# Attention scores in three passes over four 32-row tiles of TensorE, with operands copied inside SBUF

## The chip, the cores and the metric

The kernel runs as one program on all 8 NeuronCores of one Trainium2 chip (two dies of four cores). The time is the device time of the slowest core in microseconds. Each core has TensorE (matrix products, with weight loads recorded apart), VectorE, ScalarE, GpSimd (POOL) and SyncE (SP), which only issues DMAs here. The engines run their own instruction streams in order and meet through semaphores.

## The reference, cut to what matters

The input `x` is 2048 tokens of 128 features. The block is an attention followed by a gated feed-forward, each behind a normalisation that is scaled and shifted by vectors made from a conditioning vector:

```
mod = silu(c) @ wmod                      # six vectors: sa, ca, ga, sb, cb, gb
h   = layernorm(x) * (1 + ca) + sa
v   = log_map(h)                          # clip to +-8, square sums, roots, arccosh
q, k, vv = v @ Wq.T, v @ Wk.T, v @ Wv.T   # 16 heads of 8 features
g   = metric(h)                           # two small tanh layers
sc  = (q * g) @ k.T / sqrt(8)             # per head, 2048 x 2048
out = softmax(sc) @ vv                    # per head
x   = x + ga * project(0.1 * out @ Wo.T)  # clip to +-8 and one square root per token
h   = layernorm(x) * (1 + cb) + sb
x   = x + gb * ((silu(h @ wg.T) * (h @ wu.T)) @ wd.T)
```

The score contraction is over only 8 features per head. Float32 accuracy is kept by splitting q and k into three bfloat16 parts each, whose nine products are summed.

## The kernel before, in words

Each core takes 256 of the 2048 queries and all keys. Its own tokens come first in `x_tm`. Keys are handled in four blocks (`NB`) of 512 tokens, heads in four groups (`NG`) of four (`GH`), and a block's tokens in four tiles of 128 (`TPB`). `ORDER` (L51) lists the 64 steps (block, group, tile). One step is the scores of 128 keys by 256 queries for four heads, one exponential over 128 x 1024 numbers, and four products with the values.

**Operands.** A head's score is one matmul over a contraction of 128 rows: 72 rows hold the nine pairs of parts times eight features (`SHIFT_ROW` = 72), the next rows of `K_op` hold ones and row 72 of `Q_op` holds a negative shift that keeps the exponential in range. To lay the parts out so, VectorE and ScalarE write them into `q_parts` and `k_parts`, SP stores them to DRAM (`store_q`, `store_k`, L263 and L272), waits for the stores, and loads them back in threefold copies (`load_q` L275, `load_k` L266). `pad_k` (L257) fills the rows from 72 on with ones, 896 KB a block. The shift is a bound from the norms of q and k, computed after the first keys, and is put into `Q_op` by the DMA of L304.

**The order on SP** is written out by hand (L284 to L320): pad, stores of q and k as the parts come, q for group 0, k for group 0, shift, q for the rest, k for the other groups, the feed-forward weights, and then block by block pad, three stores, a wait for them, four loads.

**The order on TensorE** is `attend` (L589). It goes in pairs of steps: inserts of this pair if there are any, two calls of `score` (L544, matmuls in L563), then the two `product`s (L567, matmuls in L576) of the pair before. The products are float32 and use four 32-column tiles, one head each. They accumulate in PSUM banks 6 and 7 over the whole loop. Scores, and inserts too, go round three slots of two banks each (`TURNS`, `slot_of`, `claim`): whoever takes a slot waits until its last user's result is read. Each score step signals for itself, and `product` waits for the exponential of its own step. The inserts for blocks 1 to 3 are the transposes of `sp_tm` (L508, pairs 2, 10, 18) and `project` (L582, pairs 3, 11, 19), which makes the keys (L586) and values (L515).

**ScalarE** in the loop does the 64 exponentials (L428) and, ahead of the steps of `LOG_AT`, a small logarithm (L403) that the next block's features need.

**VectorE** runs the feature chain of the next block beside the loop: `centre` (L700), `normalise` (L705), `clip` (L708), `square` (L711), `cosh` (L717), then `distance` and `to_log` around two powers on POOL (L347), `factor`, the copy of the transposes (L869), the copy of the keys (L871), `keep_values` (L769) into `V_op`, and the three key parts (L874, L759, L878, L763). Everything is in the order of that list.

**Ahead of the loop** TensorE fills its waits with matmuls on ones (`keep_warm`, L453), 6 + 8 + 6 of them behind the gates' product, the last six behind a wait for the stores of k. L598 then sets banks 6 and 7 to zero. The first score waits for the shift, the q and k loads and the value copy.

**The tail** (L610 on TensorE, L904 on VectorE) copies banks 6 and 7 out (L909), lets TensorE place numerators and denominators of all heads (L614), takes the reciprocal (L912, L914), multiplies (L917), projects with Wo in 32-column tiles (`by_columns`, L444 to L448), clips (L924), and goes on through the second normalisation and the feed-forward. A flag at the end decides whether the whole attention is repeated with exact shifts; with these inputs it is not.

## Time and profile before

| what | value |
|---|---|
| median of 3 runs | 128.38 us (128.08 to 130.49) |
| profiled execution | 129.56 us, span of its slowest core (core 4) 127.7 us |
| spans of the cores 0 to 7 | 122.4, 123.3, 124.6, 124.5, 127.7, 124.3, 126.5, 125.1 us |
| mean granted TensorE clock, cores 0 to 7 | 0.984, 0.979, 0.980, 0.969, 0.957, 0.970, 0.970, 0.979 |
| TensorE matmul | 108.5 us busy, 85% of the span, 1053 instructions |
| ScalarE | 74.8 us, 59% |
| VectorE | 66.8 us, 52% |
| POOL | 19.9 us, 16% |
| DMA | 13.74 MB in 9829 packets, mean 108 GB/s |

The span goes from the first to the last instruction of a core; the profiled execution's own time adds what lies around it (1.9 us). A granted clock of 1.00 is TensorE's upper level of 2.4 GHz, 0.50 the lower one of 1.2 GHz. Matmuls overlap, so the mean length of one is not what one costs; the distance between the starts is. The stages of core 4 are: up to 33 us the first block's features, q, k and shift, 33 to 106 us the loop of 64 steps, 106 to 123 us the tail, then the output's DMA and the flag.

### The profile page before, as it was taken

Reading aid. Unit: us, or ns where it says so; the run is one execution under the profiler, and the core shown is the slowest. Engines: PE = TensorE matmul, PEld = TensorE weight load, DVE = VectorE, ACT = ScalarE, POOL = GpSimd, SP = SyncE. Lnnn points to the kernel's source line nnn. Section 1 sums busy time; section 2 is a strip of 40 time slices with the busy share of each in tenths; the row PEclk is TensorE's granted clock in tenths of the full one; section 3 lists DMA queues with packets and bytes.
Section 4 is the critical chain, followed back from the end, with each engine's and each line's share of the span. In section 5 each row is a group of like instructions: output and inputs, shape, how many; then the busy total and the mean of one; then the engine's idle time right before and its main releaser. Section 6 shows DMA issues by size and latency. Waiting matters only on the chain.

```text
span 127.7 us, 2663 instructions; the slowest of 8 cores (122.4 to 127.7 us)
## 1 busy us (share of the span) xinstructions
PE 108.5 (85%) x1053; PEld 59.9 (47%) x1055; DVE 66.8 (52%) x266; ACT 74.8 (59%) x94; POOL 19.9 (16%) x21
## 2 busy tenths in 40 slices
PE   5999679980699999699999999999999996685930
PEld 1345245530446665356665565656555552231530
DVE  5687777886052796332696343891000202987820
ACT  4016616400386499698499996799999997001300
POOL 8433700025004003500002500000000000022000
PEclk9999977998559999999999999999999999999998
DMA  2489972447899861688632788326700000000010
GB/s 76 90 169 270 201 125 64 144 110 131 167 221 208 137 171 15 124 224 185 120 126 71 165 226 163 84 82 123 241 10 0 5 0 0 0 0 0 5 41 8
DMA packets 9829, 13.74 MB, mean 108 GB/s; under 512 B 952, under 2 KB 7880, under 8 KB 9816
## 3 DMA queue, kind: packets, MB, share of 16 engines
q1 hardware_dynamic: 9528, 13.42, 46.7%
q10 hardware_dynamic: 288, 0.13, 0.5%
q8 instruction: 9, 0.15, 0.5%
q14 instruction: 4, 0.03, 0.1%
HBM read 7.97 MB, written 1.90 MB: 77 GB/s over the span
## 4 chain that ended last, share of the span: by engine, by line
PE 67%; DMA 10%; DVE 9%; ACT 4%; POOL 3%; issue 3%; SPq 1%; DVEq 0%; ACTq 0%
PE ps L563 25%; PE ps L576 25%; DMA Q_op<-shift_bf 5%; PE ps L446 4%; DMA cols<-columns_dram 3%; PE ps L453 3%; PE ps L586 2%; PE ps L515 2%; ACT probs L428 2%; DVE rec_T L914 1%; PE ps L508 1%; DMA k_scr<-k_parts 1%; PE ps L523 1%; POOL pair_root L347 1%; POOL tail_small L367 1%
## 5 line engine op out<-in xcount | busy, mean ns | idle before, releaser
L428 ACT ACTIVATE probs<-ps 128x1024 f32<-128x1024 f32 x64 | 62.0, 1021 | 19.1 <-PE ps L563 18.2
L563 PE MATMUL ps<-Q_op,K_op 128*128 128x256 bf16 x256 | 34.9, 282 | 5.8 <-DMA Q_op<-shift_bf 4.6
L576 PE MATMUL ps<-probs,V_op 128*32 128x256 f32 x512 | 35.1, 392 | 0.2 <-ACT probs L428 0.2
L563 PEld LDWEIGHTS ps<-Q_op,K_op 128*128 128x128 bf16 x256 | 23.7, 100 | 19.2 <-issue 11.2
L453 PE MATMUL ps<-ones_bf 128*128 128x512 bf16 x73 | 19.8, 415 | 3.1 <-DVE ones_bf L670 1.5
L576 PEld LDWEIGHTS ps<-probs,V_op 128*32 128x32 f32 x512 | 13.5, 110 | 13.2 <-issue 7.2
L453 PEld LDWEIGHTS ps<-ones_bf 128*128 128x128 bf16 x75 | 7.5, 105 | 12.8 <-issue 3.1
L909 DVE COPY O_sb<-ps 128x512 f32<-128x512 f32 x2 | 1.4, 691 | 19.6 <-PE ps L576 19.6
L347 POOL TENSOR_TENSOR small<-small,half 128x4 f32<-128x4 f32 x4 | 4.0, 1008 | 40.6 <-DVE small L717 40.6
L347 POOL TENSOR_TENSOR pair_root<-pair_in,half 128x8 f32<-128x8 f32 x4 | 6.5, 1636 | 4.4 <-DVE pair_in L732 4.4
L367 POOL TENSOR_TENSOR tail_small<-tail_small,half 128x2 f32<-128x2 f32 x1 | 0.8, 802 | 40.2 <-DVE tail_small L930 40.2
L432 ACT ACTIVATE h_T<-ps,mod 128x256 f32<-128x256 f32 x1 | 0.6, 566 | 9.8 <-PE ps L629 9.8
L515 PEld LDWEIGHTS ps<-w_att_sb,vT 128*128 128x128 f32 x32 | 4.7, 209 | 2.5 <-issue 2.5
L871 DVE COPY k_f<-ps 128x512 f32<-128x512 f32 x3 | 2.1, 691 | 6.6 <-PE ps L586 6.6
L347 POOL TENSOR_TENSOR small<-small,mhalf 128x4 f32<-128x4 f32 (+1 forms) x3 | 3.7, 1218 | 9.3 <-DVE small L696 9.3
L700 DVE SCALAR_TENSOR_TENSOR h_tm<-x_tm,mv,mod 128x128 f32<-128x128 f32 x16 | 4.6, 346 | 0.3 <-ACT mod L384 0.3
L705 DVE SCALAR_TENSOR_TENSOR h_tm<-h_tm,small,mod 128x128 f32<-128x128 f32 x16 | 4.6, 344 | 0.3
L746 DVE SCALAR_TENSOR_TENSOR small<-small 128x4 f32<-128x4 f32 x4 | 0.7, 164 | 7.6 <-ACT small L403 7.6
L515 PE MATMUL ps<-w_att_sb,vT 128*128 128x128 f32 x32 | 4.5, 288 | 0.0
L508 PE MATMUL ps<-fixed_sb,sp_tm 128*128 128x128 f32 x16 | 2.8, 290 | 1.7 <-DVE sp_tm L750 1.7
L342 POOL MEMSET V_op<- 128x4352 f32 x1 | 3.7, 3724 | 0.0
L508 PEld LDWEIGHTS ps<-fixed_sb,sp_tm 128*128 128x128 f32 x16 | 1.7, 141 | 4.0 <-DVE sp_tm L750 2.4
(147 smaller groups left out, 103.3 us busy)
## 6 DMA issues: line engine op xcount, KB each, us to landing
K_op<-k_scr SPq DMA_DIRECT2D x16, 288.0 KB
K_op<-ones_bf SPq DMA_DIRECT2D x4, 896.0 KB
k_scr<-k_parts SPq DMA_DIRECT2D x12, 128.0 KB, 1.8
x_tm<-x_dram SPq DMA_DIRECT2D x4, 256.0 KB, 5.2
Q_op<-q_scr SPq DMA_DIRECT2D x3, 144.0 KB
w_att_sb<-w_att_dram SPq DMA_DIRECT2D x2, 128.0 KB, 4.2
wmod_sb<-wmod_dram SPq DMA_DIRECT2D x1, 256.0 KB, 7.8
q_scr<-q_parts SPq DMA_DIRECT2D x3, 64.0 KB
```

What stands on the lines that cost most here:

```text
L342: pool.memset(V_op[:, :, :], 1.0).then_inc(S["ones_ready"], 1)
L347: pool.tensor_tensor(dst, src, of, ALU.pow).then_inc(S["pow_out"], 1)
L428: act.activation(probs[:, j % PROBS, :], score_slot(p, j), ACT.Exp).then_inc(S["exped"], 1)
L446: ins = pe.matmul(to[CW * c:CW * (c + 1), :], weights[:, CW * c:CW * (c + 1)], moving, start=start, stop=stop, tile_position=(0, CW * c))
L453: ins = pe.matmul(to, ones_bf[:, 0:P], ones_bf[:, 0:BT], start=True, stop=True)
L508: ins = pe.transpose(to, sp_tm[:, TPB * b + t, :], ident_sb)
L515: ins = pe.matmul(to[:, P * t:P * (t + 1)], vT[:, b % 2, P * t:P * (t + 1)], wv_sb, start=True, stop=True)
L563: ins = pe.matmul(score_slot(p, j)[:, i // 2, QT * (i % 2):QT * (i % 2 + 1)], K_op[:, b, h, P * t:P * (t + 1)], Q_op[:, h, :], start=True, ...
L576: ins = pe.matmul(sums(g)[32 * i:32 * (i + 1), :], V_op[:, kt, VW * h:VW * h + 32], probs[:, j % PROBS, QT * i:QT * (i + 1)], start=False, ...
L586: pe.matmul(keys_bank(b), wk_sb, vT[:, b % 2, :], start=True, stop=True).then_inc(S["k_ps"], 1)
L700: vec.did(dve.scalar_tensor_tensor(h_tm[:, t, :], x_tm[:, t, :], mv[:, t, 0:1], ca1, ALU.subtract, ALU.mult))
L705: return dve.scalar_tensor_tensor(h_tm[:, t, :], h_tm[:, t, :], rstd[:, t:t + 1], sa, ALU.mult, ALU.add)
```

## The change

The score contraction is laid out anew, and several things follow from it.

- **Scores.** A head's operands now fill 32 rows: for each of its eight features three k parts and a row of ones (`KS` = 4). Row tile i of the array (`tile_position=(32 i, 0)`) holds head i of the group. One matmul contracts 32 rows, and three passes with three layouts of q (part n of q in the three rows of each feature) sum to the nine products. A pair of steps is 2 key tiles x 3 passes x 4 heads = 24 matmuls of 256 columns where there were 8. The shift sits in the ones row of the first feature, in pass 0.
- **Slots.** Heads 0 and 1 of both key tiles go to the first slot of the pair, heads 2 and 3 to the second. So one signal comes per pair, the scores wait for the first exponential of the pair before, and the products of a pair wait for both of its exponentials.
- **Operands.** `K_op` is 4 times smaller, `Q_op` has 3072 columns for 4096. Both are filled by copies from SBUF to SBUF, straight from `k_parts` and `q_parts`, with no DRAM between. The features are no longer permuted. The ones of `k_parts` come from a memset on POOL ahead of that of `V_op`; block 0, group 0 gets its ones by a DMA of its own.
- **Inserts.** They stand between the scores of their pair and the products of the pair before, in a bank of the slot that the next pair's scores will take. Transposes are at pairs 3, 11, 19, keys at 4, 12, 20, the values in two halves at 6 and 7, 14 and 15, 22 and 23. The next pair's scores wait for VectorE's copy out of the bank.
- **VectorE.** The copies of the values of blocks 1 and 2 move into the next block's chain, the first half behind `cosh`, the second behind `distance`; those of block 3 come after the chain. At the start the shift's first operation comes ahead of the low key part, and the value copy behind the shift.
- **Tail.** It works in two halves of heads. The first is placed ahead of the last products; the projection sums two matmuls over 64 rows. The floor and the factor of 10 are folded into the copy of banks 6 and 7. `by_columns` goes, in the feed-forward too.
- **Filler.** 6 + 8 + 8 matmuls ahead of the loop, the last eight behind a wait for the shift.

```diff
-TRANSPOSE_AT = {2: 1, 10: 2, 18: 3}
-PROJECT_AT = {3: 1, 11: 2, 19: 3}
-LOG_AT = {2: 1, 18: 2, 34: 3}
...
+TRANSPOSE_AT = {3: 1, 11: 2, 19: 3}
+KEYS_AT = {4: 1, 12: 2, 20: 3}
+VALUES_AT = {6: (1, 0), 7: (1, 1), 14: (2, 0), 15: (2, 1), 22: (3, 0), 23: (3, 1)}
+LOG_AT = {5: 1, 19: 2, 35: 3}
...
-        K_op = sb("K_op", [P, NB, H, BT], BF16)
-        Q_op = sb("Q_op", [P, H, QT], BF16)
+        K_op = sb("K_op", [P, NB, NG, BT], BF16)
+        Q_op = sb("Q_op", [P, NG, PARTS, QT], BF16)
...
+        def free_bank(pair, i):
+
+            return bank(2 * ((2 * pair - 1) % SLOTS) + i)
+
+        def pair_of(table, what):
+            return next(pair for pair in table if table[pair] == what)
+
         def transposes_bank(b):
-            return bank(slot_of(TURNS[0].index((TRANSPOSES, b))) if b else 4)
+            return free_bank(pair_of(TRANSPOSE_AT, b), 0) if b else bank(4)
 
         def keys_bank(b):
-            return bank(slot_of(TURNS[0].index((PROJECTIONS, b))))
-
-        def values_bank(b):
-            return bank(slot_of(TURNS[0].index((PROJECTIONS, b))) + 1)
-
-        M_bank = bank(7)
+            return free_bank(pair_of(KEYS_AT, b), 0)
+
+        def values_bank(b, half):
+            return free_bank(pair_of(VALUES_AT, (b, half)), 0)[:, 0:QT]
...
+            def rows_of(g):
+                return slice(RT * g, RT * (g + 1))
+
+            def load_part(g, n):
+
+                sp.dma_start(K_op[n:P:KS, 0, g, :], k_parts[rows_of(g), 0, n, :]).then_inc(K_loaded[0][g], 16)
...
+                sp.dma_start(K_op[:, b, g, :], k_parts[rows_of(g), b, :, :]).then_inc(K_loaded[b][g], 16)
+
+            def load_q(g):
+
+                for r in range(PARTS):
+                    sp.dma_start(Q_op[r:P:KS, g, :, :], q_parts[rows_of(g), :, :]).then_inc(Q_loaded[g], 16)
...
-            pad_k(0)
+            sp.dma_start(K_op[PARTS:P:KS, 0, 0, :], ones_bf[0:RT, :]).then_inc(K_loaded[0][0], 16)
             sp.wait_ge(S["Q_zero"], 1)
             sp.wait_ge(S["q_hi"], 1)
-            store_q(0)
             sp.wait_ge(S["q_mid"], 1)
-            store_q(1)
+            sp.wait_ge(S["q_low"], 1)
+            load_q(0)
             sp.wait_ge(S["k_hi"], 1)
-            store_k(0, 0)
-            sp.wait_ge(S["q_low"], 1)
-            store_q(2)
+            load_part(0, 0)
             sp.wait_ge(S["k_mid"], 1)
-            store_k(0, 1)
+            load_part(0, 1)
             sp.wait_ge(S["k_low"], 1)
-            store_k(0, 2)
-            sp.wait_ge(S["q_st"], 16 * PARTS)
-            load_q(0)
-            sp.wait_ge(k_st[0], 16 * PARTS)
-            load_k(0, 0)
+            load_part(0, 2)
             sp.wait_ge(S["shift_ready"], 1)
-            sp.dma_start(Q_op[SHIFT_ROW:SHIFT_ROW + 1, :, :], shift_bf).then_inc(S["shift_in"], 16)
-            load_q(1)
+            sp.dma_start(Q_op[PARTS:P:RT, :, 0, :], shift_bf).then_inc(S["shift_in"], 16)
+            sp.wait_ge(S["parts_ones"], 1)
             for g in range(1, NG):
+                load_q(g)
...
-                pad_k(b)
                 sp.wait_ge(S["k_hi"], b + 1)
-                store_k(b, 0)
                 sp.wait_ge(S["k_mid"], b + 1)
-                store_k(b, 1)
                 sp.wait_ge(S["k_low"], b + 1)
-                store_k(b, 2)
-                sp.wait_ge(k_st[b], 16 * PARTS)
...
+            pool.memset(k_parts[:, :, PARTS, :], 1.0).then_inc(S["parts_ones"], 1)
...
-                    act.wait_ge(S["scores"], STEPS * p + j + 1)
-                    act.activation(probs[:, j % PROBS, :], score_slot(p, j), ACT.Exp).then_inc(S["exped"], 1)
+                    act.wait_ge(S["scores"], STEPS // 2 * p + j // 2 + 1)
+                    act.activation(probs[:, j % PROBS, :], score_slot(j), ACT.Exp).then_inc(S["exped"], 1)
...
-            pe.wait_ge(k_st[0], 16 * PARTS)
-            keep_warm(6, bank(4))
-
-            def score(p, j):
-
-                b, g, t = ORDER[j]
-                if p == 0 and j == 0:
+            pe.wait_ge(S["shift_ready"], 1)
+            keep_warm(8, bank(4))
...
+                if pair:
+                    pe.wait_ge(S["exped"], STEPS * p + 2 * pair - 1)
+                if p == 0 and pair - 1 in TRANSPOSE_AT:
+                    pe.wait_ge(S["vT_dve"], TRANSPOSE_AT[pair - 1] + 1)
+                if p == 0 and pair - 1 in KEYS_AT:
+                    pe.wait_ge(S["k_kept"], KEYS_AT[pair - 1])
+                if p == 0 and pair - 1 in VALUES_AT:
+                    of, half = VALUES_AT[pair - 1]
+                    pe.wait_ge(S["v_done"], values_before(of) + half + 1)
+                for k in range(2):
+                    for n in range(PARTS):
+                        for i in range(GH):
+                            rows = slice(RT * i, RT * (i + 1))
+                            ins = pe.matmul(score_slot(2 * pair + i // 2)[:, i % 2, QT * k:QT * (k + 1)],
+                                            K_op[rows, b, g, P * (t + k):P * (t + k + 1)], Q_op[rows, g, n, :],
+                                            start=n == 0, stop=n == PARTS - 1, tile_position=(RT * i, 0))
                 ins.then_inc(S["scores"], 1)
...
+            def product(p, pair):
+
+                b, g, t = ORDER[2 * pair]
+                pe.wait_ge(S["exped"], STEPS * p + 2 * pair + 2)
                 if p == 0 and g == 0 and t == 0:
-                    pe.wait_ge(S["v_done"], b + 1)
-                for i in range(GH):
-                    h = GH * g + i
-                    ins = pe.matmul(sums(g)[32 * i:32 * (i + 1), :],
-                                    V_op[:, kt, VW * h:VW * h + 32], probs[:, j % PROBS, QT * i:QT * (i + 1)],
-                                    start=False, stop=kt == NT - 1 and g % 2 == 1, tile_position=(0, 32 * i))
...
+            def insert(pair):
+
+                if pair in TRANSPOSE_AT:
+                    transposes(TRANSPOSE_AT[pair])
+                if pair in KEYS_AT:
+                    b = KEYS_AT[pair]
+                    pe.wait_ge(S["exped"], 2 * pair)
+                    pe.wait_ge(S["vT_dve"], b + 1)
+                    pe.matmul(keys_bank(b), wk_sb, vT[:, b % 2, :], start=True, stop=True).then_inc(S["k_ps"], 1)
+                if pair in VALUES_AT:
+                    b, half = VALUES_AT[pair]
+                    pe.wait_ge(S["exped"], 2 * pair)
+                    values(b, values_bank(b, half), range(2 * half, 2 * half + 2))
+
+            def place(p, half):
+
+                pe.wait_ge(S["o_evac"], 2 * p + half + 1)
+                if half == 0:
+                    pe.wait_ge(S["exped"], STEPS * p + STEPS - 2)
+                for what, to, done in ((place_den, DEN_BANK[half], "den_placed"), (place_num, NUM_BANK[half], "num_placed")):
+                    for t in range(NQ):
+                        for g in range(2):
+                            at = P // 2 * t + 32 * g
+                            ins = pe.matmul(bank(to)[at:at + 32, 0:P], what, O_sb[:, 2 * half + g, P * t:P * (t + 1)],
+                                            start=True, stop=True, tile_position=(0, at))
+                    ins.then_inc(S[done], 1)
+
+            def project_out(t, half):
+
+                of = slice(P // 2 * t, P // 2 * (t + 1))
+                return pe.matmul(bank(t)[:, 0:P], att_T[of, half, :], wo_sb[of, half, :], start=half == 0, stop=half == 1)
...
-                        if p == 0 and pair in TRANSPOSE_AT:
-                            transposes(TRANSPOSE_AT[pair])
-                        if p == 0 and pair in PROJECT_AT:
-                            project(PROJECT_AT[pair])
-                        score(p, 2 * pair)
-                        score(p, 2 * pair + 1)
+                        score(p, pair)
+                        if p == 0:
+                            insert(pair)
+                    if pair == STEPS // 2:
+                        place(p, 0)
                     if pair:
-                        product(p, 2 * pair - 2)
-                        product(p, 2 * pair - 1)
+                        product(p, pair - 1)
+                pe.wait_ge(S["norm"], 2 * p + 1)
+                for t in range(NQ):
+                    project_out(t, 0)
                 pe.wait_ge(S["ffn_ready"], 3)
-                pe.wait_ge(S["o_evac"], 2 * (p + 1))
-                for what, to, done in ((place_den, bank(1), "den_placed"), (place_num, bank(0), "num_placed")):
-                    for g in range(NG):
-                        ins = pe.matmul(to[32 * g:32 * (g + 1), 0:QT], what, O_sb[:, g, :], start=True, stop=True,
-                                        tile_position=(0, 32 * g))
-                    ins.then_inc(S[done], 1)
-                keep_warm(6, bank(5))
-                pe.wait_ge(S["norm"], p + 1)
+                place(p, 1)
+                keep_warm(3, bank(7))
...
-            k_low(0)
             dve.wait_ge(S["kmax_ready"], 1)
             dve.wait_ge(S["nq_ps"], 1)
             dve.tensor_scalar(shift_f, bank(3)[0:H, 0:QT], kmax[0:H, 0:1], 2.0 ** -60, ALU.mult, ALU.max)\
                 .then_inc(S["z_ready"], 1)
-            dve.wait_ge(S["ones_ready"], 1)
-            keep_values(0, bank(1))
+            k_low(0)
             dve.wait_ge(S["bound"], 1)
             dve.tensor_scalar(shift_bf, shift_f, -1.0 - 2.0 ** -7, HEADROOM, ALU.mult, ALU.add)\
                 .then_inc(S["shift_ready"], 1)
+            dve.wait_ge(S["ones_ready"], 1)
+            keep_values(0, bank(1))
...
                     dve.wait_ge(x_in[2], 16)
                     for t in range(2 * TPB, 3 * TPB):
                         statistics(t)
+                else:
+                    keep_half(b - 1, 0)
                 distance(b)
                 if b == 1:
                     dve.wait_ge(x_in[3], 16)
                     for t in range(3 * TPB, NT):
                         statistics(t)
+                else:
+                    keep_half(b - 1, 1)
                 to_log(b)
...
-                keep_values(b, values_bank(b))
...
+            keep_half(NB - 1, 0)
+            keep_half(NB - 1, 1)
...
+                    placed_den, placed_num = bank(DEN_BANK[half])[:, 0:P], bank(NUM_BANK[half])[:, 0:P]
+                    dve.wait_ge(S["pv_done"], 2 * p + half + 1)
                     if p:
                         dve.wait_ge(S["y_stored"], 16 * NQ)
-                    dve.tensor_copy(flat(O_sb[:, 2 * i:2 * i + 2, :]), bank(6 + i)).then_inc(S["o_evac"], 1)
-                placed_num, placed_den = bank(0)[:, 0:QT], bank(1)[:, 0:QT]
-                dve.wait_ge(S["den_placed"], p + 1)
-                tail.did(dve.tensor_scalar(rec_T[:, :], placed_den, SUM_FLOOR, 10.0, ALU.max, ALU.mult))
-                tail.after()
-                tail.did(dve.reciprocal(rec_T[:, :], rec_T[:, :]))
-                tail.after()
-                dve.wait_ge(S["num_placed"], p + 1)
-                dve.tensor_tensor(att_T[:, :], placed_num, rec_T[:, :], ALU.mult).then_inc(S["norm"], 1)
-                tail.did(dve.tensor_copy(den_T[:, :], placed_den))
-                tail.did(dve.tensor_copy(num_T[:, :], placed_num))
-
+                    dve.tensor_scalar(flat(O_sb[:, 2 * half:2 * half + 2, :]), bank(6 + half), least_c, times_c,
+                                      ALU.max, ALU.mult).then_inc(S["o_evac"], 1)
+                    dve.wait_ge(S["den_placed"], 2 * p + half + 1)
+                    tail.did(dve.reciprocal(rec_T[:, half, :], placed_den))
+                    tail.after()
+                    dve.wait_ge(S["num_placed"], 2 * p + half + 1)
+                    dve.tensor_tensor(att_T[:, half, :], placed_num, rec_T[:, half, :], ALU.mult).then_inc(S["norm"], 1)
```

## Rows read from the trace of the kernel before

**Rows 1.** the page: busy times, costliest groups, DMA issues (last column: us to landing).

```profile
PE 108.5 (85%) x1053; PEld 59.9 (47%) x1055; DVE 66.8 (52%) x266; ACT 74.8 (59%) x94; POOL 19.9 (16%) x21
...
L428 ACT ACTIVATE probs<-ps 128x1024 f32<-128x1024 f32 x64 | 62.0, 1021 | 19.1 <-PE ps L563 18.2
...
k_scr<-k_parts SPq DMA_DIRECT2D x12, 128.0 KB, 1.8
```

**Rows 2.** the chain of waits, core 4, pairs with inserts (start us, us, what).

```profile
38.28 0.59 PE ps L508 x4
...
40.74 1.05 PE ps L586 x2
...
41.80 0.89 PE ps L515 x8
...
42.69 0.87 PE ps L563 x8
...
43.56 1.00 PE ps L576 x16
...
44.56 0.98 PE ps L563 x8
```

**Rows 3.** timeline of core 4 (start us, us, engine, line), and the tile ps.

```profile
38.70 1.04 PE L563 MATMUL ps<-Q_op,K_op 128*128 128x256 bf16 x8
...
39.34 1.94 ACT L428 ACTIVATE probs<-ps 128x1024 f32<-128x1024 f32 x2 [1.51 <-PE ps L563]
...
L576 PE MATMUL ps<-probs,V_op x32: 379/379/404, 62.9 to 65.5; 128*32 128x256 f32 x32
```

**Rows 4.** timeline of core 4 ahead of the loop.

```profile
23.61 4.26 PE L453 MATMUL ps<-ones_bf 128*128 128x512 bf16 x19
...
25.01 0.28 DVE L836 TENSOR_SCALAR shift_bf<-shift_f 16x256 bf16<-16x256 f32 x1 [0.33 <-ACT shift_f L419]
...
26.34 0.63 SPq L304 DMA_DIRECT2D Q_op<-shift_bf  x1
...
27.71 0.59 PE L598 MATMUL ps<-ones_bf,zero_bf 128*128 128x512 bf16 x2
...
32.92 3.57 PE L563 MATMUL ps<-Q_op,K_op 128*128 128x256 bf16 x16 [4.62 <-DMA Q_op<-shift_bf]
```

**Rows 5.** timeline of core 6: first scores, last products.

```profile
32.26 0.60 PE L563 MATMUL ps<-Q_op,K_op 128*128 128x256 bf16 x4 [2.81 <-DMA Q_op<-shift_bf]
...
105.34 0.64 PE L576 MATMUL ps<-probs,V_op 128*32 128x256 f32 x8 [0.16 <-ACT probs L428]
```

**Rows 6.** timeline of core 4, POOL at the start.

```profile
7.28 1.01 POOL L347 TENSOR_TENSOR small<-small,mhalf 128x4 f32<-128x4 f32 x1 [2.74 <-DVE small L696]
```

**Rows 7.** timeline of core 4, VectorE's chain of block 1 into block 2.

```profile
41.84 0.69 DVE L871 COPY k_f<-ps 128x512 f32<-128x512 f32 x1 [2.24 <-PE ps L586]
...
43.34 0.42 DVE L874 CAST k_parts<-k_f 128x512 bf16<-128x512 f32 x1
...
49.42 0.17 DVE L717 TENSOR_SCALAR small<-small 128x4 f32<-128x4 f32 x1
```

**Rows 8.** the chain of waits, core 4, the tail.

```profile
106.41 0.04 issue
...
108.00 0.67 PE ps L614 x8
...
109.15 1.76 DVE rec_T L914
...
111.42 0.69 PE ps L446 x16
...
112.13 0.44 DVE sp L924
```

**Rows 9.** core 5: timeline, then a window (engines' busy us, PEclk, DMA share, GB/s).

```profile
31.01 0.83 PE L563 MATMUL ps<-Q_op,K_op 128*128 128x256 bf16 x5 [2.14 <-DMA Q_op<-shift_bf]
...
32.00:34.80 2.80, 2.80 (x19) 1.61 (x20) 1.38 (x9) 2.80 (x5) 0.10 (x1) 0.50 0.75 191
```

## What the change was forecast to do, and why

> **What bounds the kernel now.** I read the page first: TensorE is busy 85% of the span, ScalarE 59%, nearly all of that in the 64 exponentials (L428) [rows 1]. Shares over a whole span hide the stages, so the chain of waits in order of time comes next. In it the scores (L563) and the products (L576) follow each other without a gap: 0.98 us for the eight score matmuls of a pair of steps, 1.00 us for its products, so 1.98 us a pair [rows 2]. That view tells who bounds the loop; the timeline of single instructions tells by how much. Behind an insert the same scores take 0.87 us, 0.109 us each, so 0.11 us of the 0.98 is the change from the 32-column tiles back to the full array. ScalarE is close behind: one exponential lasts 1.02 us [rows 1], two in a row 1.94 [rows 3], so they start 0.92 apart and ScalarE could do a pair in 1.84 us. TensorE bounds the loop, by 0.14 us a pair; any gain there beyond that meets ScalarE. Three times a block's inserts (0.59, 1.05 and 0.89 us, [rows 2]) stands in TensorE's order with nothing to cover it.
>
> Then the stretch ahead of the loop. The shift is ready at 25.29 us, its DMA is issued at 26.34 and the first score starts at 32.92, 4.62 us of TensorE's idle time being that DMA's [rows 4]. It differs by core: on core 6 the first score starts at 32.26, 2.81 us after the filler work [rows 5]. Core 4 ends last, core 6 next.
>
> **The start.** SP no longer waits for any store, sends 32 KB of ones where it sent 896, and issues three q loads and three k copies of 32 to 48 KB each ahead of the shift. VectorE moves the shift ahead of two copies, so it is ready 0.2 to 0.5 us earlier, near 24.9. I bound the landing of the shift's DMA by the 6.5 us it takes now (its queue is full of pads and broadcasts) and by an ordinary small transfer, 1.8 us (k_scr) [rows 1]; I take 2, since what stood ahead of it is mostly gone. It then lands near 27.5, and what is late next is TensorE's own filler: 22 warm matmuls for 20, at 0.21 us, and two zeroing ones. Those start at 27.71 [rows 4], so now at 28.15, and the first score at 28.6 instead of 32.92: 4.3 us earlier on core 4. On core 6 they start at 32.26 - 2.81 - 0.59 = 28.86 [rows 5], so its first score comes at 29.7, 2.55 us earlier. Behind the shift SP now issues nine q loads and three k loads; at the 0.63 us of the shift's own issue [rows 4] group 1 is issued by 28.0 and landed by 30, wanted by pair 2 at 32.4, and the last, by 33.1, is wanted by pair 6 near 40: hidden. In later blocks four copies replace three stores and four broadcasts, and pair 8 wants them 3 us after they can land. POOL's new memset of 2048 elements a partition stands ahead of V_op's of 4352, which ends by 4.54, so by its rate it takes at most 2.1 us; POOL idles 2.74 us before its first power [rows 6]. Hidden too; without that cover it would put up to 2.1 us on every core.
>
> **The loop, without inserts.** A pair's scores are now 24 matmuls of 256 columns, in six passes of four row tiles. No row of before shows row tiles. Bounds: full overlap, 6 x 0.109 = 0.65 us; none, 24 x 0.109 = 2.62. The nearest row is the products' column tiles: 16 matmuls in 1.00 us [rows 2] that last 379 to 404 ns each [rows 3] are six at a time, which is four tiles in parallel. I take 0.65, so TensorE needs 0.65 + 0.10 + 1.00 = 1.76 a pair, under ScalarE's 1.84.
> But the waits have moved too. A pair's scores now write heads 0, 1 to one slot and 2, 3 to the next, so none may start before the first exponential of the pair before has ended, and no exponential may start before all 24 are done. That is a ring: exponential 1.02, its signal 0.04 [rows 8], scores 0.65, and 0.20 from the last score's column to the exponential's start (38.70 + 4 x 0.109 to 39.34, [rows 3]): 1.91 us a pair. So steady state gains only 0.07 us a pair, and each further 0.1 us in the scores costs the loop 0.1 x 32, less what the inserts' slack takes back.
>
> **The inserts.** They stand between scores and products now, and the slack of 0.15 us a pair covers a part of each. Transposes 0.55 - 0.15 = 0.4, keys 0.97 - 0.15 = 0.8, the two halves of the values 0.45 - 0.15 = 0.3 each: 1.8 us a block, 5.4 for three (now 2.3 a block).
> **A new wait.** Whoever takes an insert's bank is the next pair's scores, and they wait for VectorE to empty it. For transposes and keys VectorE stands ready. For the values of blocks 1 and 2 it does not: the copy of the first half comes in VectorE's order only behind the next block's centring, normalising, clipping and squares. From the key copy at 41.84 to the last of these at 49.42 are 7.6 us, less the 0.74 by which the old value copy held up the next cast (43.34, against 42.60 without it): some 7.0 us with its own duration, then 0.44 for 256 columns out of PSUM [rows 7, 8]. Counted from the start of pair 4's scores: keys inserted at 0.8, key copy 1.10 later (40.74 to 41.84, [rows 2, 7]) at 1.9, bank free at 9.3 to 9.4. Pair 7 would start its scores at 2.7 + 1.9 + 2.2 = 6.8. So it waits 2.5 us, with the products of pair 6 and ScalarE's next exponentials queued behind it; again at pair 15. Block 3 has nothing of the kind behind it, as its copies follow the last key part. The second halves come 2 us later and just fit. That is 5.0 us.
> Sum from first score to the end of the last exponential: 31 starts x 1.91 = 59.3, inserts 5.4, waits 5.0, last pair 0.65 + 0.20 + 0.92 + 1.02 = 2.8: 72.5 us. Now it is 106.41 - 32.92 = 73.5 on core 4 and 73.0 on core 6. The loop's gain is spent in the two waits.
>
> **The tail.** Now 5.7 us from the end of the last exponential (106.41) to the clip (112.13) [rows 8]. The last products come as four groups, not two: +0.43. Placing is half as wide, 0.46 for 0.67 plus 0.02; the reciprocal does 128 columns, 0.88 for 1.76, and its scaling op (of 256 columns, 0.44 like the clip) is folded into the copy; normalising 0.23 for 0.44; the output projection 0.45 for 0.69. Together -1.6 us. The first half lies behind the last two exponentials.
>
> **The clock.** On core 5 an idle time of 2.14 us ahead of the first scores stands before a stretch at a granted clock of 0.50 [rows 9], the lower level. The new waits are of 2.5 us, so the clock may fall in them. While it is down TensorE's 1.76 become 3.5; a stretch of 3 us costs 1.5. I take one such loss on the core that ends last; ends none and two.
>
> **Sum.** Core 4: -4.3 - 1.0 - 1.6 = -6.9. Core 6: -2.55 - 0.5 - 1.6 = -4.65, from 126.5 to 121.9: now the last. Against the span of 127.7 that is -5.8, with the clock -4.3. The profiled execution took 129.56 us, 1.18 above the median; I carry the same difference over to the median, as nothing shows which core is last there: 128.38 - 4.1 = **124.3 us**, 3.2% less.
>
> **Rivals.**
> (a) The row tiles overlap in part. For: nothing of before shows them. Against: the column tiles do it in full. At 0.85 us a pair the ring has 2.11, the loop +4.9: 129.2, no change.
> The Trainium skill (TensorE: Matmul & The Clock Gate, "Measured speedup vs the span model") gives 3.07 times for four row tiles, which would make 2.62 / 3.07 = 0.85 us; an estimate by that page, and by the column tiles' rows here it would be 0.65.
> (b) Slower: the same place with a higher price. The gain is gone at 0.82 us of scores a pair, and 2% are lost at 0.93. At two tiles at a time, 12 x 0.109 = 1.31 us, the ring has 2.57: +16, 140 us.
> (c) The waits on VectorE do not come, because the loop is slower to reach pair 7 or VectorE sooner. Against: the order is fixed. Then -5.0 and no clock loss: 117.8.
> (d) The start stays late, the shift's DMA still taking 6.5 us from 25.4: first score at 31.9 on core 4, which then ends at 124.7: +2.3 with the clock, 126.6.
>
> **Chances.** Forecast 0.54 (own range 122 to 127), (a) 0.19, (b) 0.12, (c) 0.08, (d) 0.07. Range 120.5 to 130: it takes in (a) and (d) with the clock and tile bounds of the forecast, and leaves out (b) and (c). About 2%, 125.8 to 130.9, can't be told from no change. Faster: 0.44 of the forecast, 0.03 of (a), all of (c), 0.02 of (d): 0.57. Same: 0.10 of the forecast, 0.14 of (a), 0.05 of (d): 0.29. Slower: (b) and 0.02 of (a): 0.14.
>
> **What would show it.** First scores near 28.6 to 29.7 us with no DMA ahead of them. 24 score matmuls in 0.65 to 0.75 us. Pairs 1.9 us apart late in the loop, with exponentials that wait about 0.07 us a pair. Two holes of about 2.5 us in TensorE at pairs 7 and 15, released by the copy to V_op, perhaps with a granted clock of 0.50 behind them. Clip 4.1 us behind the last exponential. Pairs over 2.0 us apart, or no holes, would prove me wrong.

## The result, and the profile after

The changed kernel took 129.34 us (median of 4 runs, 129.21 to 129.5) against 129.37 for the kernel before on the same chip (median of 4, 128.08 to 130.49). The ratio is 1.0087 with a 95% interval of 1.0059 to 1.0116, so the change costs 0.9%, by two executions of the kernel before and four of the changed one; in some executions of any kernel one die runs longer at a lower granted clock, and such executions are in the medians and ranges of this text but not in its ratios. The forecast was 124.3 us, 3.2% less. **It was wrong**: a clear gain was forecast and a small loss came, though the range of 120.5 to 130 holds the time.

The profiled execution took 129.50 us, with a span of 127.7 us on core 3. The page of the changed kernel, in the columns of [rows 1]:

```profile
PE 105.3 (82%) x1502; PEld 55.2 (43%) x1502; DVE 67.0 (52%) x272; ACT 74.8 (59%) x94; POOL 21.6 (17%) x22
...
DMA packets 5413, 5.81 MB, mean 45 GB/s; under 512 B 900, under 2 KB 4756, under 8 KB 5396
...
PE 45%; ACT 21%; DVE 18%; issue 4%; POOL 3%; DMA 3%; DVEq 0%; ACTq 0%
...
L403 ACT ACTIVATE probs<-ps 128x1024 f32<-128x1024 f32 x64 | 62.2, 1021 | 19.6 <-PE ps L528 18.5
...
L528 PE MATMUL ps<-Q_op,K_op 32*128 32x256 bf16 x768 | 26.9, 270 | 7.2 <-DVE V_op L764 4.3
```

The chain of work that ended last had these shares in the kernel before:

```profile
PE 67%; DMA 10%; DVE 9%; ACT 4%; POOL 3%; issue 3%; SPq 1%; DVEq 0%; ACTq 0%
```

TensorE is still busy 82% of the span (85% in [rows 1]), so the busy share says little of the change. The share of the chain says more: ScalarE has 21% of it for 4%, because exponentials (L403) now stand in it in the loop. And the score matmuls (L528) waited 4.3 us for V_op's copy, L764.

By stages, from the traces of all eight cores, mean in us. The loop goes from the first score to the end of the last exponential.

| | first score | loop | last exp. to clip | clip to y | y to end | end |
|---|---|---|---|---|---|---|
| before | 30.90 | 72.68 | 5.73 | 10.70 | 4.79 | 124.80 |
| after | 28.72 | 77.47 | 4.51 | 10.78 | 4.85 | 126.33 |
| difference | -2.2 | +4.8 | -1.2 | +0.1 | +0.1 | +1.5 |

Start and tail won 3.4 us, and the loop lost 4.8. By the starts of the score matmuls, on the mean of the cores, the loop's 4.8 is made of 4.45 for the two waits on VectorE, 1.15 for the lower clock behind one of them, 0.9 for the steady pairs (2.008 us for 1.98, 31 times) and 0.2 for the last pair, less 0.2 in the inserts and less 1.8 of waits that only the kernel before had: 0.9 in its first two pairs and 0.9 ahead of the first scores of a later block, mostly block 1's (1.16 us of idle time on core 4, 1.39 on core 6).

**The ring.** The chain of waits on core 3 late in the loop, where no insert stands (start us, us, what):

```profile
98.07 0.86 PE ps L528 x24
98.95 1.95 ACT probs L403 x2
...
100.94 1.07 PE ps L544 x16
...
102.09 0.86 PE ps L528 x24
102.97 1.03 ACT probs L403
104.00 0.05 issue
104.05 0.86 PE ps L528 x24
```

From one set of scores to the next but one are 4.02 us, so 2.01 us a pair, where before had 1.98 and the forecast 1.91. The last three lines are the forecast's ring: exponential 1.03, signal 0.05, scores. From 104.05 back to 102.09 is 1.96. The other pair takes 2.05, and the timeline of TensorE on the same core shows what differs (start us, us, engine, line; in brackets idle time before it):

```profile
96.90 8.01 ACT L403 ACTIVATE probs<-ps 128x1024 f32<-128x1024 f32 x8
98.04 0.58 PEld L528 LDWEIGHTS ps<-Q_op,K_op 32*128 32x128 bf16 x24 [0.52 <-issue]
98.07 0.84 PE L528 MATMUL ps<-Q_op,K_op 32*128 32x256 bf16 x24
...
98.89 1.07 PE L544 MATMUL ps<-probs,V_op 128*32 128x256 f32 x16
100.03 0.56 PEld L528 LDWEIGHTS ps<-Q_op,K_op 32*128 32x128 bf16 x24 [0.55 <-ACT probs L403]
100.03 0.83 PE L528 MATMUL ps<-Q_op,K_op 32*128 32x256 bf16 x24
...
100.94 1.07 PE L544 MATMUL ps<-probs,V_op 128*32 128x256 f32 x16
...
102.09 0.84 PE L528 MATMUL ps<-Q_op,K_op 32*128 32x256 bf16 x24
```

Neither engine is full. Eight exponentials take 8.01 us, where back to back they take 7.44 (a row of the kernel with two passes, below). TensorE starts its scores 1.14 us behind the start of its products in both pairs (98.89 to 100.03, 100.94 to 102.09), where 1.00 is enough [rows 2]. So each waits for the other, as in a ring. At 100.03 the weight load was released by the exponential; at 98.04, a pair that begins a new group of keys, the row says "issue": TensorE's instructions there wait for the keys' semaphore K_loaded as well as for the exponential, and the keys had landed. From the exponential's end to the first score are 0.055 us with one wait and 0.144 with two (single records of the trace).

**The row tiles** overlap in full. The same 24 matmuls in windows of 0.11 us (count and busy us of TensorE's and the weight loads' records in each, granted clock):

```profile
98.00:98.12 0.12, 0.05 (x4) 0.08 (x8) 1.00 0.00 0
98.12:98.23 0.11, 0.11 (x8) 0.11 (x12) 1.00 0.00 0
```

Four matmuls start in the first window and four more in the second, where the first four still run (x8). In the records the first starts at 98.071 and the last at 98.640, six groups of four, 0.11 us apart, the four of a group within 13 to 26 ns of each other. So 0.68 us of scores a pair, with 0.65 forecast.

**The new waits.** VectorE's work and what waits for it, chain of core 3, pair 7, then pair 15:

```profile
46.51 0.17 DVE small L711
46.68 0.34 DVE V_op L764
47.01 0.14 issue
47.15 1.04 PE ps L528 x24
48.19 1.15 PE ps L471 x4
49.34 1.86 PE ps L544 x16
51.20 0.80 PE ps L528 x24
...
68.90 0.34 DVE V_op L764
...
70.85 1.00 PE ps L544 x16
```

Line 711 is the operation behind the squares of block 2 (`cosh`), and the copy of block 1's first half of the values (L764) comes only behind it: the forecast's hole. TensorE is idle for 1.98 us ahead of the scores of pair 7 and 2.34 ahead of those of pair 15, on every core. By starts, pair 6 takes 4.52 us and pair 14 takes 4.87, where pair 22, which has no such wait, takes 2.47: the holes cost 2.05 and 2.40, with 2.5 forecast for each. Behind the first, on this core, the products take 1.86 us where they take 1.00 at the second. The clock of core 3 says why (us, TensorE's busy time, ..., granted clock, DMA share, GB/s):

```profile
47.70:51.00 3.30, 3.30 (x32) 1.53 (x22) 1.73 (x11) 1.94 (x2) 1.70 (x2) 0.50 0.01 2
51.20:55.20 4.00, 3.72 (x84) 1.90 (x88) 0.00 (x0) 3.16 (x5) 0.00 (x0) 1.00 0.02 4
```

The granted clock is at 0.50, its lower level, for the 3.3 us behind the hole. On six cores the first hole was followed by this and the loop took 77.83 to 77.88 us; on cores 0 and 7 neither was, and it took 76.34 and 76.31. The second hole, though longer, was followed by it on no core here.

### The profile page after: what moved, and what is told of

It is laid out like the page before. It is cut to its first block, busy times and chain, and to the rows that moved or that the text cites. A ratio compares the mean times of both kernels' runs of the same rounds, so it can differ in the third digit from the quotient of the medians.

```text
span 127.7 us, 3569 instructions; the slowest of 8 cores (124.8 to 127.7 us)
## 1 busy us (share of the span) xinstructions
PE 105.3 (82%) x1502; PEld 55.2 (43%) x1502; DVE 67.0 (52%) x272; ACT 74.8 (59%) x94; POOL 21.6 (17%) x22
## 2 busy tenths in 40 slices
DMA packets 5413, 5.81 MB, mean 45 GB/s; under 512 B 900, under 2 KB 4756, under 8 KB 5396
## 4 chain that ended last, share of the span: by engine, by line
PE 45%; ACT 21%; DVE 18%; issue 4%; POOL 3%; DMA 3%; DVEq 0%; ACTq 0%
ACT probs L403 18%; PE ps L528 12%; PE ps L544 11%; PE ps L422 7%; DMA cols<-columns_dram 3%; PE ps L558 3%; PE ps L471 2%; PE ps L624 2%; DVE h_tm L699 2%; DVE h_tm L694 2%; PE ps L464 2%; DVE junk_dve L705 1%; POOL pair_root L322 1%; POOL tail_small L342 1%; DVE rk L753 1%
## 5 line engine op out<-in xcount | busy, mean ns | idle before, releaser
L403 ACT ACTIVATE probs<-ps 128x1024 f32<-128x1024 f32 x64 | 62.2, 1021 | 19.6 <-PE ps L528 18.5
L528 PE MATMUL ps<-Q_op,K_op 32*128 32x256 bf16 x768 | 26.9, 270 | 7.2 <-DVE V_op L764 4.3
L528 PEld LDWEIGHTS ps<-Q_op,K_op 32*128 32x128 bf16 x768 | 17.7, 92 | 22.2 <-issue 14.1
L422 PE MATMUL ps<-ones_bf 128*128 128x512 bf16 x74 | 21.0, 432 | 2.9 <-DVE ones_bf L664 1.5
L471 PE MATMUL ps<-w_att_sb,vT 128*128 128x128 f32 x32 | 5.8, 314 | 0.0
L914 DVE TENSOR_SCALAR O_sb<-ps,cols 128x512 f32<-128x512 f32 x2 | 1.6, 810 | 7.0 <-PE ps L544 6.9
L764 DVE COPY V_op<-ps 128x256 f32<-128x256 f32 (+1 forms) x7 | 3.2, 457 | 4.0 <-PE ps L471 4.0
L917 DVE RECIPROCAL rec_T<-ps 128x128 f32<-128x128 f32 x2 | 1.9, 958 | 6.1 <-PE ps L573 6.1
L871 DVE COPY vT<-ps 128x512 f32<-128x512 f32 x3 | 2.1, 689 | 4.9 <-PE ps L464 4.9
```

Source lines behind the costliest of these rows:

```text
L403: act.activation(probs[:, j % PROBS, :], score_slot(j), ACT.Exp).then_inc(S["exped"], 1)
L422: ins = pe.matmul(to, ones_bf[:, 0:P], ones_bf[:, 0:BT], start=True, stop=True)
L471: ins = pe.matmul(to[:, P * (t - these[0]):P * (t - these[0] + 1)], vT[:, b % 2, P * t:P * (t + 1)], wv_sb, start=True, stop=True)
L528: ins = pe.matmul(score_slot(2 * pair + i // 2)[:, i % 2, QT * k:QT * (k + 1)], K_op[rows, b, g, P * (t + k):P * (t + k + 1)], Q_op[rows, ...
L764: dve.tensor_copy(V_op[:, at, 0:H * VW].rearrange("p t (h w) -> p t h w", h=H)[:, :, :, 0:DH], of.rearrange("p (t h i) -> p t h i", t=len( ...
```

## The experiments

The theory is that the ring and the two waits spend what the smaller scores give. Rivals: the tiles or TensorE still bound a pair, or the loads do. "Loop" below is the mean over cores, and "late pairs" are pairs 24 to 30, unless said otherwise. The e kernels ran on one chip and the b kernels on another, without the changed kernel beside them. The kernel before took 129.26 to 134.17 us (7 runs) beside e1 to e4 and 129.19 to 134.66 (13 runs) beside e5, e6, e8 and e9. The kernels are therefore better compared by their loops: those of the changed kernel and its variants agree within 0.1 us between the cores where the clock doesn't fall. The two kernels on the start had one run each, beside one of before at 130.63 us.

**The two waits, removed (e2).** VectorE copies the halves of the values ahead of the next block's normalising and squares:

```diff
                     for t in range(TPB * b, TPB * (b + 1)):
                         centre(t)
+                    keep_half(b - 1, 0)
...
                 vec.did(clip(tiles(b)))
+                if b > 1:
+                    keep_half(b - 1, 1)
...
-                else:
-                    keep_half(b - 1, 0)
...
-                else:
-                    keep_half(b - 1, 1)
```

> Only VectorE's order changes: the two value copies of a block come behind the next block's centring and clipping. Theory (two waits on VectorE and the clock they cost): both holes of 2.2 to 2.4 us at pairs 7 and 15 go and the fall of the clock with them, 6.1 us; VectorE's chain is some 1.3 us later, which can put up to 0.6 us before each of two logarithms, so 123.5 to 125 us. Rival, the lost time only moves, since the transposes of the next block are late instead: at least 127 us, with holes at pairs 11 and 19.

Measured: 125.77 us (median of 4, 125.43 to 134.92), a little above the 123.5 to 125 expected. The loop is 73.31 us on the mean and within 0.03 of it on all eight cores; no clock fall. Against the two cores of the changed kernel without a fall that is 3.0 us less, against the other six 4.5. Its page, line L528, has the idle time that L764 had ended gone:

```profile
L528 PE MATMUL ps<-Q_op,K_op 32*128 32x256 bf16 x768 | 26.7, 269 | 2.9 <-ACT probs L403 1.8
```

The holes were 4.45 us together, and 3.0 came back, as a new wait of 0.74 us appeared at pairs 10 and 18 each. It is the chain of VectorE, POOL's square root and ScalarE's logarithm (L378), now what the exponentials queue behind (chain of core 3):

```profile
48.53 1.65 POOL pair_root L322
...
50.40 0.21 ACT small L378
50.61 0.92 ACT probs L403
```

**That wait, moved by one step (e5).** The same edit, and

```diff
-LOG_AT = {5: 1, 19: 2, 35: 3}
+LOG_AT = {5: 1, 20: 2, 36: 3}
```

> The value copies early as before, and the logarithm of blocks 2 and 3 one step later (ahead of steps 20 and 36). In e2 the pairs 10 and 18 were 2.79 us long for 2.05, which is ScalarE standing before step 19 and 35 for VectorE's later chain. Theory (that wait is all that came back of the holes): both 0.74 us go, nothing new at the transposes of pairs 11 and 19, loop 73.3 to 71.8 us on every core. Rival (VectorE's chain itself is now on the path): the time shows up as a wait of the transposes for their features, loop stays above 73.

Measured: 124.69 us, ratio to before 0.960 (0.951 to 0.969). The loop is 71.84 to 71.89 us, 1.44 less, which is twice 0.72; late pairs still take 2.008 us. So holes, clock and this together are worth 6.0 us on the six cores that had a clock fall.

**Is it the idle time that brings the clock down (e9)?** Matmuls on the ones in the place of the holes, nothing else changed:

```diff
                     of, half = VALUES_AT[pair - 1]
+                    if half == 0 and of < 3:
+                        keep_warm(9, score_slot(2 * pair + 1)[:, 0, :])
```

> The changed kernel with 9 filler matmuls (1.9 us) in front of the wait for the value copy at pairs 7 and 15, where TensorE stood still for 2.2 to 2.4 us. Theory (the fall of the clock to its lower level comes from these holes and costs 1.5 us each time): no stretch at 0.50 between 30 and 105 us on any core, loop 76.3 us on all eight, time about 127.9. Rival (the clock falls for another reason, as the power of the loop): some cores still at 77.9, time 129.3.

Measured: 129.43 us (median of 10, 128.45 to 133.1), ratio 0.993 (0.989 to 0.998). The loop came as expected, 76.21 to 76.26 on all eight cores: no core has the 77.87, and the granted clock is 1.00 between 30 and 105 us on all of them. The time of 127.9 did not come: in the profiled execution the first scores started 0.66 us later on the mean than in that of the changed kernel, on core 1 at 30.79 us, which has nothing to do with the holes. The window around the first hole on core 3, in this kernel:

```profile
44.00:52.00 8.00, 8.00 (x129) 4.25 (x117) 5.40 (x29) 4.84 (x6) 2.64 (x2) 1.00 0.30 69
```

and in the changed kernel:

```profile
44.00:52.00 8.00, 6.02 (x90) 3.17 (x92) 4.63 (x26) 3.39 (x4) 2.64 (x2) 0.79 0.31 67
```

TensorE busy 8.00 us of 8.00 against 6.02, clock 1.00 against 0.79. The fall was the hole's doing, and its price is 77.86 - 76.23 = 1.6 us.

**What bounds a pair (e3)?** The third pass of the scores is left out (so the scores lack the products with q's third part):

```diff
-                    for n in range(PARTS):
+                    for n in range(PARTS - 1):
...
-                                            start=n == 0, stop=n == PARTS - 1, tile_position=(RT * i, 0))
+                                            start=n == 0, stop=n == PARTS - 2, tile_position=(RT * i, 0))
```

> Left out: the third of the three score passes, so the scores lack the products with q's last part. Scores of a pair take 0.22 us less. Ring theory: late pairs fall from 2.01 only to ScalarE's own 1.84 and the exponentials are back to back; loop shorter by 0.17 x 31 = 5.3 us less what the holes at pairs 7 and 15 grow, about 124.5 us. Rival, TensorE bounds a pair: late pairs fall by the whole 0.22 to 1.79. Rival, ScalarE bounds already: late pairs stay at 2.01 and the time at 129.3.

Measured: 127.2 us (2 runs), not the 124.5 expected. Late pairs fall from 2.008 to 1.834 us, on every core. Timeline of core 4 (columns as above):

```profile
91.67 7.44 ACT L403 ACTIVATE probs<-ps 128x1024 f32<-128x1024 f32 x8
91.83 1.07 PE L544 MATMUL ps<-probs,V_op 128*32 128x256 f32 x16 [0.21 <-ACT probs L403]
92.83 0.62 PE L528 MATMUL ps<-Q_op,K_op 32*128 32x256 bf16 x16
93.66 1.07 PE L544 MATMUL ps<-probs,V_op 128*32 128x256 f32 x16 [0.21 <-ACT probs L403]
```

TensorE now waits for ScalarE, which runs its exponentials back to back: the 1.84 us of the forecast as ScalarE's floor. The two passes left out of a pair (one for each key tile) are 0.22 us, and 2.008 - 0.22 = 1.79 lies below that floor, so the pair stops at it. So ScalarE alone did not bound the changed kernel's pairs, and the scores are paid for down to its floor. A pair bound by TensorE alone would have stopped at the same floor, so that this run doesn't exclude; what does is the 1.14 us above, where TensorE needs 1.00. The holes got longer (pairs 6 and 14 take 4.74 and 5.09 us), which gave back part: a loop of 71.85 us on the one core without a clock fall. Two cores had one fall and five had two, up to 74.71.

**The second wait, hoisted (e1).** K_loaded is waited for ahead of the products of the pair before (loaded holds the waits on Q_loaded and K_loaded that stood there):

```diff
-                if p == 0 and t == 0:
+                if p == 0 and pair == 0:
...
+                            if pair + 1 < STEPS // 2:
+                                loaded(pair + 1)
```

> Only the wait for a group's keys moves, from the group's first scores to ahead of the products before them. Ring theory (exponential, signals, scores, exponential): the pairs that start a group lose their second wait, about 0.09 us each, so late pairs go from 1.96 and 2.05 alternating to 1.96 all, the loop from 77.9 to about 76.5 us, the time from 129.3 to about 128. Rival, TensorE's own work or ScalarE bounds a pair: no change, 129.3.

Measured: 130.18 us (129.64 to 130.94), where about 128 was expected. Late pairs take 1.979 us instead of 2.008, and on the cores without a clock fall the loop is 76.04, 0.3 us less than in the changed kernel. So late pairs gain 0.03 of the 0.045 us that the second wait was worth on the mean of two. The timeline of core 0 shows where the rest is (the idle time in brackets):

```profile
94.58 0.62 PEld L549 LDWEIGHTS ps<-probs,V_op 128*32 128x32 f32 x16 [0.42 <-issue]
94.61 1.07 PE L549 MATMUL ps<-probs,V_op 128*32 128x256 f32 x16 [0.17 <-ACT probs L403]
...
95.62 0.83 PE L533 MATMUL ps<-Q_op,K_op 32*128 32x256 bf16 x24
```

The second wait now stands ahead of the products, and they start 0.144 us behind their exponential, where with one wait it is 0.052. The scores then follow 1.00 us behind the products' start, TensorE's own pace, and that is 0.04 us later than the exponential would let them: 0.02 a pair. Where the first half of the values is inserted (pairs 6, 14, 22) the moved wait costs 0.09 us instead of saving it, so the loop gains less than the late pairs promise. With the values' copies moved as well (e4):

> Both moves of the first two. If the ring and the VectorE waits are separate terms they add: 6.1 + 1.4 less up to 1.2 for the later chain, 122 to 123.5 us. If one hides the other the sum is smaller, 124 to 126.

Measured: 125.63 us, with 122 to 123.5 expected; the loop is 73.21, 0.1 less than with the copies alone. What is left of the ring's excess, 1.979 against 1.91, is 0.055 for 0.04 of signal, 0.68 for 0.65 of scores, 0.01 in the exponential's start, and the 0.02 of TensorE's own pace.

**The order of the row tiles (e8).** All three parts of one tile, then the next tile:

```diff
-                    for n in range(PARTS):
-                        for i in range(GH):
+                    for i in range(GH):
+                        for n in range(PARTS):
```

> The changed kernel with the score matmuls in another order only: three passes of one row tile, then those of the next, so that neighbours in TensorE's queue mostly stand in the same row tile. If the full overlap of the passes (0.109 us for four) rests on the interleaving, a pair's scores go from 0.68 towards 2 x (4 x 3 - 3) x 0.109 = 2.0 us (only the ends of neighbouring tiles overlap), pairs to about 3.2 us and the time above 160 us. If TensorE reorders by itself, no change, 129.3.

Measured: 131.52 us (2 runs). Late pairs take 2.055 us, only 0.05 more. In the timeline of core 3 its 24 matmuls take 0.86 us, where the changed kernel's take 0.84. The theory that only neighbouring instructions on different tiles run side by side falls, and the 160 us that went with it. What lets three matmuls of one tile stand back to back at no price stays open.

**Why the start is earlier (b1, b2).** In the kernel before, the shift's DMA is issued from ScalarE's queue; SP waits at the same place:

```diff
             sp.wait_ge(S["shift_ready"], 1)
-            sp.dma_start(Q_op[SHIFT_ROW:SHIFT_ROW + 1, :, :], shift_bf).then_inc(S["shift_in"], 16)
...
+            act.wait_ge(S["shift_ready"], 1)
+            act.dma_start(Q_op[SHIFT_ROW:SHIFT_ROW + 1, :, :], shift_bf).then_inc(S["shift_in"], 16)
```

> The kernel before, with the shift's DMA issued from ScalarE's queue instead of SP's, at the same point of the program, 0.3 to 1 us earlier in time; SP still waits for the shift before it goes on. In the kernel before the first score starts at 30.9 us on the mean of the cores, 3.3 us behind the zeroing matmuls. Theory of the forecast (the DMA is late because SP's queue is full of what was put there ahead of it): on another queue it lands in about 2 us, near 28, and the first score starts at 28.2 to 28.7 us; the whole kernel is some 2 us faster. Rival (the 16 DMA engines themselves are full with the pads, stores and loads of q and k, whatever queue): the first score moves by the earlier issue alone, 30.0 to 30.9 us.

Measured: 128.9 us. The first score comes 3.28 us behind the start of the zeroing matmuls on the mean of the cores (3.29 before): nothing. The timeline of core 3 of this kernel:

```profile
26.07 0.60 ACTq L422 DMA_DIRECT2D Q_op<-shift_bf  x1
26.26 0.82 SPq L269 DMA_DIRECT2D K_op<-k_scr  x1
...
31.31 2.94 PE L564 MATMUL ps<-Q_op,K_op 128*128 128x256 bf16 x14 [2.25 <-DMA K_op<-k_scr]
```

The shift's DMA was issued as soon as the shift was ready and had landed in 3.8 us here and in 2.8 on the mean of the cores, for 4.4 before. But the first score then waited for the load of the first keys. And with SP holding back the later loads until the shift has landed:

```diff
+            sp.wait_ge(S["shift_in"], 16)
             load_q(1)
```

> The kernel before, with SP waiting until the shift has landed before it issues the loads of q of group 1, of k of groups 1 to 3 and of the feed-forward weights. If what delays the shift is the loads issued after it, the shift lands in about 2 us and the first score starts at 28.2 to 28.7 us (mean of the cores; 30.9 before), though pair 2 may then wait for its q and k. If what delays it is what stands ahead of it (the pads, the stores, the loads of group 0), the first score stays at 30.5 to 30.9 us.

Measured: 131.18 us. The shift lands in 3.5 us on the mean instead of 4.4, and the gap is 2.55 us, 0.74 less; the rest stands. The loop pays for it (75.1 instead of 72.7), as the loads come later. So neither theory holds alone: the loads behind the shift cost 0.7 us, the queue of the shift's own DMA nothing, and the rest must come from what stands ahead of it, the loads of q and k above all, which neither run moved. That the changed kernel has no late load because it moves 5.81 MB in all, where before had 13.74, is argued and not shown.

**The best version (e6).** With no DMA late, the filler ahead of the first scores (the last eight matmuls of it) is what is late. The values' copies and logarithm as above, and

```diff
-            keep_warm(8, bank(4))
+            keep_warm(4, bank(4))
```

> e5 with 4 filler matmuls for 8 behind the wait for the shift. Theory (filler is what is late at the start, the shift's DMA lands about 1 us before the first score): first score 0.85 us earlier on every core, loop unchanged, time 0.85 us under e5. Rival (a DMA is late just behind it, or the idle time lets the clock fall): less than 0.3 us, or a loop longer by 1.5 us on some cores.

Measured: 123.52 us (123.33 to 123.95), ratio to before 0.952 (0.946 to 0.958). Loop 71.87, first score 28.55 on the mean (29.35 in the kernel with 8 of them in the same batch). Of the 0.85 us expected 0.80 came. It is faster than both kernels.

## Why the prediction was wrong

**Start** (-4.3 us on core 4, -2.55 on core 6; first scores at 28.6 and 29.7): right in what it waits for. First scores came at 29.38 and 29.28 on these two, -3.5 and -3.0, and at 28.72 on the mean, so the two sizes missed by 0.8 and 0.4 in opposite ways. TensorE's own filler and the zeroing matmuls, and no DMA, are what it waits for on all eight cores:

```profile
28.46 0.59 PE L591 MATMUL ps<-ones_bf,zero_bf 128*128 128x512 bf16 x2
28.99 0.56 PEld L528 LDWEIGHTS ps<-Q_op,K_op 32*128 32x128 bf16 x24 [0.42 <-issue]
```

(timeline of core 3). The reason given, a full queue ahead of the shift, was only part of it.

**Row tiles** at 0.65 us a pair: right, 0.68. Rival (a) falls: at 0.85 us of scores the pair would have taken 2.2, and it takes 2.01. The 0.85 was an estimate from the 3.07 times of the Trainium skill (TensorE: Matmul & The Clock Gate, "Measured speedup vs the span model"); here the overlap was the full four times.

**The ring: the step that failed.** The mechanism was right and the size was off: 1.91 us forecast, 1.96 and 2.05 in turn measured. A steady state that was to gain 0.07 us a pair lost 0.03. The terms: scores 0.68 for 0.65, signal 0.055 for 0.04, 0.21 for 0.20 from the last column to the exponential, and 0.09 for a second wait ahead of every other pair's scores, which wasn't in the sum at all. 31 x 0.098 = +3.0 us.

**Inserts** at 1.8 us a block: too low. Pairs with transposes, keys and half values take 2.51, 2.83, 2.47 and 2.41 us, so 0.50 + 0.82 + 0.46 + 0.40 = 2.2 over the 2.008, and block 1's transposes take 2.78, another 0.27. Half of the values' matmuls take not half of 0.89 but 0.64. The 0.55 and 0.97 that the forecast takes for transposes and keys are below its own rows, 0.59 and 1.05 [rows 2], and it doesn't say why. Three blocks: +1.4 us.

**The two waits** at 2.5 us each: right in place and releaser, 2.05 and 2.40 in size: -0.5 us. The bank came free 9.4 us behind the start of pair 4's scores, as forecast; but the pairs in between were slower, so pair 7 would have come at 7.3 and not at 6.8. So the waits came out shorter because ring and inserts came out longer. Rival (c) falls.

**The clock**, one fall for 1.5 us on the core that ends last: right, on six of eight cores, for 1.5 to 1.6. Between none, one and two it was a choice, and other runs of the same holes had two falls on some cores (e1, e3).

**The tail** at -1.6: -1.22, on all cores. Its chain on core 3:

```profile
106.92 1.11 PE ps L544 x16
...
108.06 0.82 DVE O_sb L914
...
109.02 0.46 PE ps L573 x8
...
109.50 0.97 DVE rec_T L917
...
110.50 0.30 DVE att_T L920
...
110.84 0.52 PE ps L580 x4
```

Products 1.11 and placing 0.46 are as forecast. The copy that does the scaling too took 0.82, where I put nothing on top of the plain one's 0.70 (107.16 in the chain of the kernel before, core 4, between rows of [rows 8]):

```profile
107.16 0.70 DVE O_sb L909
```

The reciprocal took 0.97 for 0.88, normalising 0.30 for 0.23, the projection 0.52 for 0.45. I had halved durations with the width; each kept a part that didn't shrink. The forecast's own terms also add up to -1.53, not to the -1.6 it states. +0.4 us.

**The sum.** Forecast for the last core: a span of 121.9 + 1.5 = 123.4; measured 127.7 on core 3. Ring +3.0, inserts +1.4, waits -0.5, tail +0.4 make +4.3. Core 3 also starts 0.7 us before the 29.7 taken, and its stretch from y to the end is 0.7 longer than the mean of before, so these cancel; 4.3 is the difference. The result is no rival's: it is the forecast's own mechanism with three terms too small, and the fourth only 0.5 too large. Two slips in the recorded sums change nothing of this: the span's -4.3 became -4.1 in the time (124.1 would follow), and rival (d)'s core 4 would end at 124.1, not at 124.7.

How near the kernel was to a gain is shown by the best version. The forecast had said that the loop's gain goes into the two waits; moving two copies on VectorE and the logarithms on ScalarE takes 6 us out of the loop (on the cores with a clock fall) and shorter filler 0.8 us out of the start, with late pairs still at 2.008 us.

## What to carry to other kernels

Where a change moves a loop's bound from one engine's busy time to a ring through two engines, size the ring from starts in the trace with every wait in it: terms of 0.03 to 0.09 us times 31 were larger than the gain. An insert or an operation cut in half costs more than half. And where the new order needs a copy from another engine, move that copy in the same change: here that was worth 3.0 us, and 4.5 where the clock had fallen.

## What was not expected of the hardware

- Four row tiles ran fully side by side: 24 matmuls of 256 columns in six steps of 0.11 us, whether the program goes round the tiles or through each in turn (0.05 us a pair more).
- A second wait, on a semaphore already reached, put the matmuls 0.144 us behind the exponential instead of 0.055. Ahead of the products it cost the same 0.09, so hoisting it there gave back only 0.03 a pair.
- An idle time of 1.98 us in TensorE's work was followed by the lower clock on six of eight cores and cost 1.5 us beyond itself; a later one of 2.34 us was followed by it on none in the same execution. Matmuls for nothing in both holes ended that.
